# Slot groups in another order, and the places and shares of a tile read from PSUM

## What was changed

The steps take the slot groups in another order: groups 0 to 26 of the first half, the 32 of the second half, and then groups 27 to 31 of the first (`group_of_step`); the tables of columns and of due groups follow. Places and shares of a tile lie side by side in one tile `pos_rw`. In steps 10 to 25 ScalarE copies a tile's places and shares into PSUM bank 1, and VectorE's match and product read them there. Bank 1 becomes free for this because the transposed slots now use bank 0 alone in every step, where they took banks 0 and 1 in turn from step 8 on.

```diff
+HALF_0_FIRST = 27
...
+def group_of_step(s):
+
+    if s < HALF_0_FIRST:
+        return s
+    return s - HALF_0_FIRST + GROUPS if s < HALF_0_FIRST + GROUPS else s - GROUPS
...
-        rw = keep("rw", [P, TILES, NE])
-        pos = keep("pos", [P, TILES, NE])
+        pos_rw = keep("pos_rw", [P, TILES, 2, NE])
+        pos, rw = pos_rw[:, :, 0, :], pos_rw[:, :, 1, :]
...
-        def xT_bank(s):
-            return 0 if s < EARLY else s % 2
-
         def up_bank(s):
             return 2 if s < EARLY else 2 + 2 * (s % 2)
 
         def tiles_sync(sp):
             def rows_of(d, s):
-                g = s % GROUPS
-                return d[s // GROUPS][g * G_ROWS:(g + 1) * G_ROWS, :].rearrange("(p t) e -> p t e", t=GROUP)
+                h, g = divmod(group_of_step(s), GROUPS)
+                return d[h][g * G_ROWS:(g + 1) * G_ROWS, :].rearrange("(p t) e -> p t e", t=GROUP)
 
             def load(s):
-                if s % GROUPS == 0:
-                    sp.wait_ge(slots_filled[s // GROUPS], 16 * HT * 8)
+                if group_of_step(s) % GROUPS == 0:
+                    sp.wait_ge(slots_filled[group_of_step(s) // GROUPS], 16 * HT * 8)
                 if s >= X_RING:
                     sp.wait_ge(slot_xT_ps, s - X_RING + 1)
                 sp.dma_start(slot_x[:, s % X_RING, :, :], rows_of(slots_d, s)).then_inc(slot_x_in[s % X_RING], 16)
...
-                bk = xT_bank(s) if isinstance(s, int) else r2
-                a_.activation(slot_xT[:, r2, :], bank[bk][:, :], ACT.Copy).then_inc(slot_xT_ready, 1)
+                a_.activation(slot_xT[:, r2, :], bank[0][:, :], ACT.Copy).then_inc(slot_xT_ready, 1)
...
+            def places_out(n):
+                act.wait_ge(wk_ready, n + 2)
+                tile = pos_rw[:, bass.ds(n, 1), :, :].rearrange("p a k e -> p (a k e)")
+                a_.activation(bank[1][:, 0:2 * NE], tile, ACT.Copy).then_inc(places_moved, 1)
...
-                        step(s, (WEIGHTS_FROM + k) % STEPS)
+                        r4 = (WEIGHTS_FROM + k) % STEPS
+                        transposed(s + 1, (r4 + 1) % 2)
+                        silu(s, r4 % 2)
+                        places_out(i * STEPS + k)
+                        hidden_transposed(s - 1, (r4 - 1) % 2)
                         rows_out(s - 2, (WEIGHTS_FROM + k - 2) % RING)
...
-                mine, slots = pos[:, bass.ds(n, 1), :], pos8[:, bass.ds(n, 1), :].rearrange("p a k -> p (a k)")
-                share = rw[:, bass.ds(n, 1), :]
-                dve.wait_ge(wk_ready, n + 1)
+                mine, share = (bank[1][:, a:a + NE].unsqueeze(1) for a in (0, NE))
+                slots = pos8[:, bass.ds(n, 1), :].rearrange("p a k -> p (a k)")
+                dve.wait_ge(wk_ready, n + 2)
+                dve.wait_ge(places_moved, n + 1)
                 v.tensor_tensor(match, mine.to_broadcast([P, 8, NE]), slots.unsqueeze(2).to_broadcast([P, 8, NE]),
                                 ALU.is_equal).then_inc(match_ready, 1)
                 dve.wait_ge(match_ready, 2 * n + 1)
...
-                v.tensor_copy(tick[:, 1:2], tick[:, 0:1]).then_inc(wk_ready, 1)
+                v.tensor_copy(tick[:, 1:2], tick[:, 0:1]).then_inc(wk_ready, 2)
                 with dve.Fori(0, TILES // STEPS) as q:
                     for k in range(STEPS):
                         hidden(q * STEPS + WEIGHTS_FROM + k, (WEIGHTS_FROM + k) % 2)
                         weights_of(q, k)
-                dve.wait_ge(wk_ready, TILES + 1)
+                dve.wait_ge(wk_ready, TILES + 2)
...
-                if isinstance(s, int) and 1 <= s <= EARLY:
+                if not isinstance(s, int) or s >= 1:
                     pe.wait_ge(slot_xT_ready, s)
-                elif not isinstance(s, int) or s >= 2:
-                    pe.wait_ge(slot_xT_ready, s - 1)
-                bk = xT_bank(s) if isinstance(s, int) else r8 % 2
                 for n in range(GROUP):
-                    ins = t.transpose(bank[bk][:, n * P:(n + 1) * P], slot_x[:, r8, n, :], ident[:, :])
+                    ins = t.transpose(bank[0][:, n * P:(n + 1) * P], slot_x[:, r8, n, :], ident[:, :])
                 ins.then_inc(slot_xT_ps, 1)
...
-            for n in range(0, TILES, TILES // 2):
-                k = c.step(g.memset(pos[:, n:n + TILES // 2, :], 0.0))
+            for n in range(HT, TILES, HT // 2):
+                k = c.step(g.memset(pos_rw[:, n:n + HT // 2, :, :].rearrange("p n k e -> p (n k e)"), 0.0))
...
-                g.dma_start(blank[a], pos[:, :, :].rearrange("p n e -> p (n e)")).then_inc(slots_blank[h], 16)
+                g.dma_start(blank[a], pos_rw[:, HT:TILES, :, :].rearrange("p n k e -> p (n k e)"))\
+                    .then_inc(slots_blank[h], 16)
...
+                first, row = HALF_0_FIRST * GROUP, bank[4 + h][0:1, 0:2 * P].rearrange("p (k n) -> p k n", k=2)
                 dve.wait_ge(tile_row_ps, h + 1)
-                v.tensor_copy(tile_col[:, :, h * P:(h + 1) * P],
-                              bank[4 + h][0:1, 0:2 * P].rearrange("p (k n) -> p k n", k=2)).then_inc(tile_row_ready, 1)
+                if h == 0:
+                    c.step(v.tensor_copy(tile_col[:, :, first + P:HALVES * P], row[:, :, first:P]))
+                    v.tensor_copy(tile_col[:, :, 0:first], row[:, :, 0:first]).then_inc(tile_row_ready, 1)
+                else:
+                    v.tensor_copy(tile_col[:, :, first:first + P], row).then_inc(tile_row_ready, 1)
...
+                    first = HALF_0_FIRST if h else 0
                     k = c.step(v.tensor_scalar(due[:, h * half:(h + 1) * half],
                                                bank[4][0:1, P + h * half:P + (h + 1) * half],
-                                               float(G_ROWS - 1 + h * SLOTS), None, ALU.add))
+                                               float(G_ROWS - 1 + first * G_ROWS), None, ALU.add))
                 c.after(k)
+                late = due_late[:, 0:half]
+                c.link(v.tensor_scalar(late, bank[4][0:1, P:P + half], float(HALF_0_FIRST * G_ROWS), float(SLOTS),
+                                       ALU.is_gt, ALU.mult))
+                c.link(v.tensor_tensor(due[:, 0:half], due[:, 0:half], late, ALU.add))
```

More of the change, by code:

```diff
@@ L137, in build @@
         attention(nc, x_rows, wqkv_d, bqkv_d, wout_d, bout_d, qw_d, phase_d, gates_d, logit_d,
-                  gw_d, gbias_d, v_d, k_d, q_d, y_d, wpack_d, slots_d, out_rows, wall, w_loaded, x, xn2, rw,
+                  gw_d, gbias_d, v_d, k_d, q_d, y_d, wpack_d, slots_d, out_rows, wall, w_loaded, x, xn2, pos_rw, rw,
                   pos, pos8, rows8, tile_col, groups_due, slots_filled, ident, bank)
 def attention(nc, x_rows, wqkv_d, bqkv_d, wout_d, bout_d, qw_d, phase_d, gates_d, logit_d,
-              gw_d, gbias_d, v_d, k_d, q_d, y_d, wpack_d, slots_d, out_rows, wall, w_loaded, x, xn2, rw,
+              gw_d, gbias_d, v_d, k_d, q_d, y_d, wpack_d, slots_d, out_rows, wall, w_loaded, x, xn2, pos_rw, rw,
               pos, pos8, rows8, tile_col, groups_due, slots_filled, ident, bank):
@@ L266, in attention @@
         due = sb("due", [1, NCHUNK * 8], U32)
+        due_late = sb("due_late", [1, NCHUNK * 8 // HALVES], U32)
         at = sb("at", [P, S * 8], U32)
@@ L357, in attention @@
                              "hidT_ready", "down_ps", "slot_y_ready"))
-        match_ready, wk_ready, added, groups_stored, stored = (
-            sem(n) for n in ("match_ready", "wk_ready", "added", "groups_stored", "stored"))
+        match_ready, wk_ready, places_moved, added, groups_stored, stored = (
+            sem(n) for n in ("match_ready", "wk_ready", "places_moved", "added", "groups_stored", "stored"))
         PAIRS = S * 8
```

## The computation

```python
x = x + attention(layernorm(x))
h = layernorm(x)
rw = route(h, gate_w, gate_bias)     # [T, 64], 8 shares in a row, the rest zero
expert_out = vmap(lambda g, u, d: (silu(h @ g.T) * (h @ u.T)) @ d.T)(Wg, Wu, Wd)
routed = einsum('eth,te->th', expert_out, rw)
out = x + routed + mlp(h, Sg, Su, Sd)
```

## The kernel as it stood

| | |
|---|---|
| time, median of 3 | 525.44 us (522.43 to 525.85) |
| profiled execution, time / span | 525.87 us / 524.1 us |
| mean granted TensorE clock | 0.856 |
| PE busy | 429.2 us (82%) |
| DVE busy | 363.3 us (69%) |
| ACT busy | 269.3 us (51%) |
| POOL busy | 300.9 us (57%) |

### Its profile

How to read it: one execution, slowest core, us unless ns; L and a number is a source line. 1 busy time by engine, 2 the same in 40 slices (tenths; PEclk the granted TensorE clock), 3 DMA queues, 4 the chain that set the end, 5 groups by cost and what they waited for, 6 DMA issues and landing times.

```text
span 524.1 us, 12135 instructions
## 1 busy us (share of the span) xinstructions
PE 429.2 (82%) x3688; PEld 351.1 (67%) x3689; DVE 363.3 (69%) x1008; ACT 269.3 (51%) x483; POOL 300.9 (57%) x364
## 2 busy tenths in 40 slices
PE   5494898898989796676436899999999999999970
PEld 2242845774567355565225789999999999999540
DVE  5977155886579888973972873888766666667762
ACT  5782466359456474023114447777666565665210
POOL 8830230023120067767777777787777777777775
PEclk9798589959885699566766789999999999999995
DMA  7239939958694119759855256677777777764332
GB/s 196 48 137 226 273 124 292 109 186 312 187 248 79 41 46 249 129 156 305 272 160 196 94 173 212 228 226 215 217 232 232 222 231 224 230 213 133 114 97 76
DMA packets 107996, 96.20 MB, mean 184 GB/s; under 512 B 34482, under 2 KB 82866, under 8 KB 107954
## 3 DMA queue, kind: packets, MB, share of 16 engines
q1 hardware_dynamic: 94290, 61.95, 45.0%
q0 software_dynamic: 12800, 33.57, 19.2%
q10 hardware_dynamic: 864, 0.14, 0.2%
HBM read 44.25 MB, written 51.38 MB: 182 GB/s over the span
## 4 chain that ended last, share of the span: by engine, by line
PE 60%; DVE 17%; DMA 12%; ACT 4%; issue 3%; SPq 1%; POOL 1%; ACTq 0%; DVEq 0%; POOLq 0%
PE bank L649 15%; PE bank L669 11%; PE bank L1756 6%; PE bank L630 5%; PE bank L660 5%; DMA vbd<-slot_rows,rows 3%; DMA kbd<-k_strips 3%; DMA yin<-y_rows 2%; PE bank L1740 2%; PE bank L1741 2%; PE bank L1743 2%; PE bank L1744 2%; DMA y_rows<-mix 2%; PE bank L1834 2%; PE bank L1736 2%
## 5 line engine op out<-in xcount | busy, mean ns | idle before, releaser
L99 POOL DMA_INDIRECT slot_rows<-xn,rows x128 | 129.1, 1009 | 72.0 <-issue 39.1
L428 POOL DMA_INDIRECT vbd<-slot_rows,rows x128 | 126.0, 984 | 39.0 <-issue 29.9
L649 PE MATMUL bank<-wall,amp 128*128 x512 | 90.7, 322 | 4.6 <-ACT amp L439 2.5
L649 PEld LDWEIGHTS bank<-wall,amp 128*128 128x128 f32 x512 | 79.5, 196 | 5.5 <-issue 5.3
L669 PE MATMUL bank<-wall,amp 88*128 x512 | 68.5, 277 | 0.5 <-DVE qs L519 0.5
L927 POOL DMA_DIRECT2D slot_rows<-pos x32 | 17.6, 564 | 88.8 <-ACT wall L1533 55.2
L513 DVE TENSOR_TENSOR sh_hid<-ex,bank 128x176 f32<-128x176 f32 x128 | 42.3, 336 | 34.4 <-ACT ex L448 28.1
L669 PEld LDWEIGHTS bank<-wall,amp 88*128 88x128 f32 x512 | 63.1, 194 | 1.3 <-issue 1.2
L439 ACT ACTIVATE amp<-bank 128x512 f32<-128x512 f32 x64 | 38.1, 596 | 33.6 <-PE bank L630 33.6
L1756 PEld LDWEIGHTS bank<-qs,kbd 128*32 128x32 f32 x1024 | 46.4, 205 | 9.8 <-DMA kbd<-k_strips 7.3
L1756 PE MATMUL bank<-qs,kbd 128*32 128x16 f32 x1024 | 46.8, 248 | 7.3 <-DMA kbd<-k_strips 6.3
(11 more groups left out here) (273 smaller groups left out, 710.2 us busy)
## 6 DMA issues: line engine op xcount, KB each, us to landing
slot_rows<-pos POOLq DMA_DIRECT2D x32, 512.0 KB, 5.5
kbd<-slot_rows SPq DMA_DIRECT2D x64, 256.0 KB
slot_rows<-qs SPq DMA_DIRECT2D x64, 256.0 KB
wall<-in_wpack SPq DMA_DIRECT2D x22, 256.0 KB
q_strips<-wall SPq DMA_DIRECT2D x16, 256.0 KB, 3.1
qs<-q_strips SPq DMA_DIRECT2D x16, 256.0 KB, 5.5
k_strips<-wall SPq DMA_DIRECT2D x8, 256.0 KB, 3.5
kbd<-k_strips SPq DMA_DIRECT2D x16, 128.0 KB, 6.4
```

Source lines behind the costliest of these rows:

```text
L99: g.indirect_dma_start(out=slots_d[m // 2][:, :], out_offset=at_k, in_=xn2[:, i, :], in_offset=None)\
L428: nc.gpsimd.indirect_dma_start(out=back[:, m % BACK, :], out_offset=None, in_=slots_d[q // 2][:, :], in_offset=at_k).then_inc(here, 16)
L649: ins = t.matmul(bank[bk + n // 2][:, n % 2 * 2 * NI:(n % 2 + 1) * 2 * NI], slot_xT[:, r4 % 2, n * P:(n + 1) * P], up_cols[:, :, bass.ds(a ...
```

## Forecast, written ahead of the run

The prediction took GpSimd, issuing scatters and then 128 gathers, to bound the kernel: 525.4 - 5.3 (13 x 0.41) = 520.1, with 0.3 kept back for a remaining hold: 520.4 us, between 518.6 and 524.0.

## Timing with the edit

New time over old: 0.9888, so faster.

The changed kernel takes 519.03 us, median of 4 (516.84 to 520.83), against 524.65 us, median of 4 (522.43 to 525.85), for the kernel before. The ratio is 0.9888, 95% interval 0.9847 to 0.9929. The forecast was 520.4 us, between 518.6 and 524.0.

What follows compares the result with a forecast made beforehand.

Steps and rivals of the forecast that it cites:

- GpSimd bounds the end: Scatters, then 128 gathers at 984 ns each: GpSimd issues them without gaps beyond 0.30 us, the last at 519 us.
- 13 holds of 0.41 us: Beside match and product: thirteen of sixteen tiles lengthen a GpSimd instruction by about 0.41 us; removing this gives 5.3 us.
- The 0.3 us kept back for a hold that remains: Allowance in the sum: 0.3 us added to 520.1 us, giving the forecast of 520.4 us.
- Which operation holds: Beside VectorE's match and product, both with two SBUF sources: GpSimd's DMA takes 1.39 us instead of 0.97, ending with the product.
- the new order keeps the gathers from waiting: Second half's groups come 15 us earlier; by itself this gains about nothing, but keeps the earlier gathers from waiting.
- the additions are off the path: ScalarE's copy, about 0.3 us, falls into its 0.38 us wait for TensorE; the one turning bank's copy ends in time.
- The slower case: Gathers from about 393 us wait for a first-half group beyond 27, stored at about 480 us; end near 610; slower 0.07.
- The other worry: VectorE and ScalarE stall on each other in sixteen steps, which would only eat the gain.

## Looking back

### Why the prediction was right, and which step of it was not

**The main cause.** GpSimd sets the end: it issues scatters and then 128 gathers 0.30 us apart, and whatever lengthens one of them moves all that follow. In the kernel before, 14 of them between 320 and 375 us took 1.36 us on average instead of 0.97, because they started inside one of two VectorE operations with both tensor sources in SBUF: the match of a tile's places with its slots, or the product with its shares. Such a lengthened instruction is called held here; it happened once in nearly every one of sixteen steps, a step being the work on one slot group. With one source of each operation in PSUM none is held there, and the last gather starts at 513.64 us instead of 519.13. With the reads put back to SBUF, and all else of the change kept, the kernel took 525.79 us, 1.0025 times the kernel before (0.9990 to 1.0060): the reads from PSUM are necessary to the gain, and the new order without them is worth nothing. They are not sufficient for the whole of it: with them and the old order of the groups the kernel took 523.2 and 523.35 us on two chips, against 525.23 and 524.03 for the kernel before beside it.

**That GpSimd bounds the end, and by how much it would be freed: right.** The forecast had 13 holds of 0.41 us, 5.3 us; the timeline of before has 5.5 us above the unheld durations there, and the last gather moved by 5.49 us. That these two agree so closely is in part luck. The last gather moved by 0.41 us because the stage began earlier, by 3.53 us over the last 64 scatters and by 1.55 us over the gathers; in the last part the held gathers gave 2.1 us and small differences elsewhere about 0.5, and one gather of the changed kernel at the very end took 1.10 us back (below). The kernel went from 524.65 to 519.03 us, 5.6 us, about 5.0 of it at a like granted clock. The 0.3 us kept back for a hold that remains was not needed beside the match and the product, where none remained.

**Which operation holds: wrong in its reading, without effect on the sum.** The prediction said that the held instruction ends with the product and took match and product as one hold. It is held only by the operation inside which it starts, and ends 0.85 us behind it; that this falls near the product's end (336.06 against 336.02 us) was an accident of the timing. The last four held gathers of the kernel before start inside the product and end 0.83 us behind it. The difference matters for half a change: with only the match reading PSUM the kernel took 523.27 us, with only the product 523.64 us, one execution each, and the held instructions still lasted 1.40 and 1.37 us. The reason is in the durations. A step lasts about 2.97 us; two unheld scatters with their gaps last 2 x (0.97 + 0.30) = 2.54 us. A hold of 0.43 us makes the two equal, so GpSimd falls into step with VectorE and meets an operation at the same place in most steps; what is lost in a step is then the step less 2.54 us, however many operations could hold. Two things in the traces bear this out. With the reads put back to SBUF the steps were 3.01 us instead of 2.96 and the held instructions 1.43 us instead of 1.39. And where, with only the product in PSUM, one step lasted 3.26 us, GpSimd ran almost free for three steps until it had drifted back. No run was made to change the length of a step on purpose.

**That the new order keeps the gathers from waiting: right, but left without a size.** Taking the first half's last five groups behind the second half was said to gain nothing by itself and to keep the earlier gathers from waiting. With the reads in PSUM and the old order the kernel took 523.35 us, median of 10 (0.9969 of the kernel before, 0.9929 to 1.0009), and the changed one 518.34 us, median of 4, on the same chip. The missing time stands in front of two gathers, the first ones that wait for stored groups of the second half: these gathers, number 64 and 68, wait above the usual 0.30 us 0.73 and 3.86 us in one trace, 0.28 and 3.87 in another, and each starts 1.18 or 1.19 us behind the issue of a store. So without the new order 4 to 4.6 us of the forecast 5.3 went into a new wait. The kernel before did not show that wait, since its gathers came late enough, but its trace holds the size: gather 68 started at 443.84 us, and by the store's issue at 439.96 us and the 1.18 us its group was free at about 441.14 us, an estimate. Its margin was 2.7 us, less than the 5.3 by which the gathers were to move. In the changed kernel this gather started at 437.48 us, 6.4 us earlier, and the store 0.4 us later, which makes a wait of about 4.1 us without the new order, as the traces have it. The order gives nothing alone and, beside the other part, 5.0 us by the medians or 3.2 us among executions at a like clock.

**That the additions are off the path: right in effect, wrong in place.** ScalarE's copy takes 0.28 us (forecast about 0.3). It was to fall into ScalarE's 0.38 us wait for TensorE, but that wait is still 0.38 us: the copy runs earlier in the step, between two other operations whose starts lie 0.44 us apart without it and 0.43 us with it. TensorE's wait for the copy out of the one bank of transposed slots is 0.8 us over the whole kernel, as before.

**The slower case did not come.** The gathers of the first half wait for no group beyond 27; all of them run at 0.30 us gaps in the changed kernel. The other worry, a stall of VectorE and ScalarE on each other, did not show either: the matches start 2.96 us apart on average in both kernels.

**What the prediction did not have.** 1.10 us of the gain was lost again at the very end. In the changed kernel the adds pile up behind the shared expert, and 12 of them run back to back (VectorE and GpSimd timelines of the changed kernel):

```profile
509.28 3.23 DVE L561 SCALAR_TENSOR_TENSOR x<-vbd,wk,x 128x128 f32<-128x128 f32 x12
...
511.29 2.05 POOL L434 DMA_INDIRECT vbd<-slot_rows,rows  x1 [0.30 <-DVE x L561]
```

The adds end at 512.51 us, the gather at 513.34 us: 0.83 us behind them, the same interval as above. A second trace of the changed kernel has a last gather of 1.80 us beside 13 adds, also ending 0.83 us behind them. The adds, too, read two tensors from SBUF. The gather at 510.03 us started inside the same row of adds and took 0.95 us; why it was not held stays open.

### To carry to other kernels

Where GpSimd issues indirect DMAs without a gap and sets the end, look at the instructions longer than their usual duration and at what VectorE was inside when they started; giving those VectorE operations a source in PSUM costs them nothing here and frees GpSimd, but all such operations of a step have to be moved, since GpSimd can fall into step with one that is left and meet it in nearly every step, as it did here. Then follow the freed engine forward and ask what it will wait for next: here that second wait took most of the gain until a change of order that is worth nothing alone removed it. How near such a wait is can be read beforehand, from the time between a store and the gather that needs it.

### What the runs showed of the hardware

- A GpSimd indirect DMA (scatter or gather) that starts inside a VectorE tensor-tensor operation of 128x512 with two SBUF sources ends 0.82 to 0.88 us behind that operation, and takes up to 1.47 us instead of 0.95 to 0.97: the earlier inside it starts, the longer (1.46 us at 0.05 us, 1.11 us at 0.41 us). Beside the same operation with one source in PSUM it takes 0.95 to 0.97 us (1.00 for the first gather), and beside the reduction too. The Trainium skill (SBUF — State Buffer, "Who interferes with whom") says that a VectorE instruction with two SBUF inputs contends with a GpSimd instruction that reads SBUF, while one with at most one SBUF input does not, outside VectorE's 2-port modes, and that the reduction never does; these traces agree. The same section infers that descriptor generation is not stalled by a tensor-tensor operation; here the indirect DMA instructions are held by one (1.42 us against 0.97), and the measurement decides.
- VectorE loses nothing when GpSimd starts later inside the operation: match and product take 0.69 us then, as in the changed kernel. Three times GpSimd started within 0.04 us of such an operation's start; it then took its usual 0.95 to 0.97 us, and VectorE's operation 0.75 to 0.77 us.
- A wait that the profile names after VectorE's adds was, by the program and the times, one for a store: two gathers in two runs started 1.18 or 1.19 us behind a store's issue. The program compares the count of stored groups with a register's value here, and the profile did not name this wait.
